# Paired one-hot loads and compares, and gather indices read from the source table, in a graph attention layer

### What does this kernel compute?

```python
xn = layernorm(x) * g1 + b1                       # x: 6250 x 256
q, k, v = xn @ Wq + bq, xn @ Wk + bk, xn @ Wv + bv   # 8 heads of 32
ep = edge_features @ We + be                      # 100000 edges x 64 -> 32
scores = sum_d(q[dst] * (k[src] + ep)) * 32**-0.5 * edge_weight
m = segment_max(scores, dst); ex = exp(scores - m[dst])
attn = ex / segment_sum(ex, dst)[dst]
out = segment_sum(attn * v[src], dst) @ Wo + bo
x1 = x + alpha * out
y = x1 + beta * (gelu(layernorm(x1) @ W1 + b1) @ W2 + b2)
return layernorm(x + y)                           # edges are sorted by dst
```

### What does the change do?

Relative rows of two groups come in one transfer, issued with the even group, into two neighbouring slots of the ring of one-hot buffers, under one of five semaphores in place of ten; its hold waits for one more transposition. VectorE compares both groups in one operation of 1,024 elements a partition, in the even group's turn. TensorE's waits count pairs. The `index` tile, the copy that filled it once a step and its semaphore are gone: each gather takes its index column from `src_item`.

```diff
--- before.py
+++ after.py
@@ -175,7 +175,6 @@
         identb = sb("identb", [P, P], bf16)
         ones = sb("ones", [P, P], fp32)
         minus = sb("minus", [1, H], fp32)
-        index = sb("index", [P, ROUND, SLOTS], i32)
         src_item = sb("src_item", [P, WIDE], i32)
         ews_item = sb("ews_item", [P, WIDE], fp32)
         keep = sb("keep", [P, ITEMS], fp32)
@@ -268,9 +267,8 @@
         s_kv = sem("kv_biased")
         s_kv_out = [sem(f"kv_stored{i}") for i in range(2)]
 
-        s_idx = sem("index_ready")
         s_in = [sem(f"rows_gathered{i}") for i in range(RING)]
-        s_rel = [sem(f"rel_rows_loaded{i}") for i in range(RING)]
+        s_rel = [sem(f"rel_rows_loaded{i}") for i in range(RING // 2)]
         s_ef = [sem(f"edge_features_loaded{i}") for i in range(ROUND)]
         s_fl = [sem(f"flags_loaded{i}") for i in range(ROUND)]
         s_fs = sem("flag_sums_loaded")
@@ -491,10 +489,10 @@
 
             def load_rel(it, c):
 
-                hold(sp, (s_hot_ps, number(it, c) - RING + 1))
-                sp.dma_start(hotT[:, c % RING, :, :].rearrange("p a e -> p (a e)"),
-                             rel_table[ds(number(it, c) * GROUP, GROUP), :].rearrange("a e -> (a e)")
-                             .partition_broadcast(P)).then_inc(s_rel[c % RING], 16)
+                hold(sp, (s_hot_ps, number(it, c) - RING + 2))
+                sp.dma_start(hotT[:, c % RING:c % RING + 2, :, :].rearrange("p c a e -> p (c a e)"),
+                             rel_table[ds(number(it, c) * GROUP, 2 * GROUP), :].rearrange("a e -> (a e)")
+                             .partition_broadcast(P)).then_inc(s_rel[c % RING // 2], 16)
 
             def load_features(it, c):
 
@@ -515,7 +513,8 @@
                 if not live(it, c):
                     return
                 name_tiles(it, c)
-                load_rel(it, c)
+                if c % 2 == 0:
+                    load_rel(it, c)
                 load_features(it, c)
                 if c % GROUPS == 0:
                     load_flags(it, c)
@@ -532,9 +531,9 @@
                     sp.wait_ge(s_tidx, 2)
                     sp.wait_ge(s_item, 2)
                     sp.wait_ge(s_tables_out, 16)
+                    load_rel(0, 0)
                     for c in range(2):
                         name_tiles(0, c)
-                        load_rel(0, c)
                         load_features(0, c)
                 for m in range(2 * (p - TURN - 4), min(2 * (p - TURN - 3), CCH)):
                     sp.dma_start(flag_table[m * P:(m + 1) * P, :], flags_out[:, m, :]).then_inc(s_tables_out, 16)
@@ -649,15 +648,14 @@
                 if not live(it, c):
                     return
                 for i in range(GROUP_ITEMS):
-                    hold(pool, (s_idx, step_of(it, c) + 1),
-                         (s_y, (number(it, c) - RING) * GROUP_ITEMS + i + 1))
+                    hold(pool, (s_y, (number(it, c) - RING) * GROUP_ITEMS + i + 1))
                     for half in range(HALVES):
                         a = i * HALVES + half
-                        j = c % GROUPS * GROUP + a
+                        j = number(it, c) * GROUP + a
                         pool.indirect_dma_start(
                             out=ring[:, c % RING, a, :], out_offset=None, in_=kv_table,
                             in_offset=bass.IndirectOffsetOnAxis(
-                                ap=index[:, c // GROUPS % ROUND, j:j + 1], axis=0)).then_inc(s_in[c % RING], 16)
+                                ap=src_item[:, j:j + 1], axis=0)).then_inc(s_in[c % RING], 16)
 
             walk(pool, group)
             gate(pool, 1)
@@ -954,7 +952,7 @@
                 if not live(it, c):
                     return
                 need(pe, s_prod, number(it, c) - 1)
-                need(pe, s_hotT, number(it, c) + 1)
+                need(pe, s_hotT, number(it, c) // 2 + 1)
                 for a in range(GROUP):
                     for part in range(3):
                         last = mm(queries_ps(c)[:, a, :], hotT[:, c % RING, a, :],
@@ -1316,18 +1314,12 @@
                     slot_table(p - TURN + 8)
 
 
-            def next_index(it, c):
-
-                if live_step(it, c):
-                    v.tensor_copy(index[:, c // GROUPS % ROUND, :], src_item[:, ds(step_of(it, c) * SLOTS, SLOTS)])\
-                        .then_inc(s_idx, 1)
-
             def onehots(it, c):
 
                 if not live(it, c):
                     return
-                dve.wait_ge(s_rel[c % RING], visits(it, c, RING) * 16)
-                hot = hotT[:, c % RING, :, :].rearrange("p a e -> p (a e)")
+                dve.wait_ge(s_rel[c % RING // 2], visits(it, c, RING) * 16)
+                hot = hotT[:, c % RING:c % RING + 2, :, :].rearrange("p c a e -> p (c a e)")
                 v.tensor_scalar(hot, hot, bcol[:, 0:1], None, ALU.is_equal).then_inc(s_hotT, 1)
 
             def add_edges(it, c):
@@ -1465,9 +1457,8 @@
                     subtract_maximum(it, first)
                 if g == 3:
                     scale_scores(it, c)
-                onehots(it, c + 2)
-                if g == 0:
-                    next_index(it, c + 2 * GROUPS)
+                if c % 2 == 0:
+                    onehots(it, c + 2)
 
             dve.wait_ge(s_tables_out, 16 * (CCH + 2))
             v.memset(link[0:1, 0], -BIG)
@@ -1476,11 +1467,8 @@
             dve.wait_ge(s_step, steps[0])
             v.memset(link[0:1, 1, 0, :, 0], -BIG)
             v.memset(link[0:1, 1, 1, :, LINK - 1], -BIG)
-            for s in range(2):
-                next_index(0, s * GROUPS)
             gate(dve, 0)
-            for c in range(2):
-                onehots(0, c)
+            onehots(0, 0)
             add_edges(0, 0)
             walk(dve, group)
             gate(dve, 1)
```

### Where does the old version spend its time?

One profiled execution on the slowest core, in us unless ns is written; L12 is line 12 of the kernel. 1 busy time (PEld: TensorE's weight loads), 2 busy tenths in 40 slices (PEclk: granted clock), 3 DMA queues, 4 the chain that ended last, 5 costly groups with the idle time before them and its releaser, 6 DMA issues. The chain is left out here.

```text
span 1980.4 us, 38735 instructions
## 1 busy us (share of the span) xinstructions
PE 1693.2 (85%) x9470; PEld 1262.4 (64%) x9470; DVE 1694.7 (86%) x3224; ACT 1192.1 (60%) x4658; POOL 1061.7 (54%) x1137
## 2 busy tenths in 40 slices
PE   6996888888888888888888888888886899999998
PEld 4553566666565666656566565555664688888886
DVE  6794999999999999999999999999995566666664
ACT  4662577777777777777777777777776122222222
POOL 4765766666666666666666666666650222222121
PEclk9997799999999999999999999999997899999999
DMA  6325887788887777887877788877871011001110
GB/s 206 111 95 191 243 237 226 230 227 230 231 233 225 224 229 225 235 233 227 240 225 231 226 233 229 228 223 222 229 218 59 22 33 33 29 25 33 33 33 27
DMA packets 208827, 341.16 MB, mean 172 GB/s; under 512 B 31239, under 2 KB 145173, under 8 KB 208613
## 3 DMA queue, kind: packets, MB, share of 16 engines
q0 software_dynamic: 70960, 235.73, 40.6%
q1 hardware_dynamic: 136117, 101.76, 17.7%
q10 hardware_dynamic: 1536, 1.21, 0.2%
HBM read 317.56 MB, written 21.02 MB: 171 GB/s over the span
## 5 line engine op out<-in xcount | busy, mean ns | idle before, releaser
L657 POOL DMA_INDIRECT sb_r_ring<-kv_table,sb_index x880 | 857.6, 975 | 447.0 <-issue 419.4
L703 ACT ACTIVATE sb_r_ring<-sb_r_ring,sb_r_tmp 128x33 f32<-128x33 f32 x3520 | 782.7, 310 | 5.9
L996 PE MATMUL ps<-sb_r_ring,sb_r_tmp 128*128 128x264 f32 x1760 | 512.3, 416 | 6.9 <-DVE sb_r_q L1436 3.1
L960 PE MATMUL ps<-sb_r_q,sb_r_tmp 128*128 x2640 | 356.4, 286 | 47.9 <-DVE sb_r_tmp L1331 24.3
L960 PEld LDWEIGHTS ps<-sb_r_q,sb_r_tmp 128*128 128x128 bf16 x2640 | 254.0, 102 | 153.5 <-issue 108.9
L996 PEld LDWEIGHTS ps<-sb_r_ring,sb_r_tmp 128*128 128x128 f32 x1760 | 313.1, 198 | 47.0 <-issue 13.7
L703 ACT ACTIVATE sb_r_tmp<-ps 1x256 f32<-1x256 f32 (+1 forms) x385 | 174.3, 453 | 267.0 <-PE ps L1004 121.2
L873 ACT ACTIVATE sb_r_ring<-ps,sb_cols 128x256 f32<-128x256 f32 x200 | 94.8, 474 | 344.0 <-PE ps L1106 344.0
L1339 DVE TENSOR_TENSOR sb_r_ring<-sb_r_ring,ps 128x1024 f32<-128x1024 f32 x220 | 267.7, 1217 | 15.9 <-DMA sb_r_ring<-kv_table,sb_index 15.8
L1349 DVE TENSOR_TENSOR sb_r_ring<-sb_r_ring,ps 128x1024 f32<-128x1024 f32 x220 | 267.2, 1214 | 0.0
L1357 DVE TENSOR_REDUCE sb_r_tmp<-sb_r_ring 128x32 f32<-128x1024 f32 x220 | 266.9, 1213 | 0.0
(11 more groups left out here) (144 smaller groups left out, 1791.4 us busy)
## 6 DMA issues: line engine op xcount, KB each, us to landing
sb_r_tmp<-rel_table SPq DMA_DIRECT2D x220, 128.0 KB
sb_r_tmp<-in_ef SPq DMA_DIRECT2D x440, 64.0 KB
sb_r_ring<-kv_table,sb_index POOLq DMA_INDIRECT x880
kv_table<-sb_r_ring SPq DMA_DIRECT2D x50, 260.0 KB, 2.1
sb_r_tmp<-flag_table SPq DMA_DIRECT2D x55, 128.0 KB, 5.1
sb_r_ring<-in_x SPq DMA_DIRECT2D x5, 1280.0 KB, 10.0
sb_r_ring<-in_x SPq DMA_DIRECT2D x25, 256.0 KB, 2.9
out<-sb_r_ring SPq DMA_DIRECT2D x25, 256.0 KB, 2.2
```

The costliest lines, as they stand in the source:

```text
L657: pool.indirect_dma_start(out=ring[:, c % RING, a, :], out_offset=None, in_=kv_table, in_offset=bass.IndirectOffsetOnAxis(ap=index[:, c // ...
L703: return nc.scalar.activation(out, in_, ACT.Copy, **kw)
L960: last = mm(queries_ps(c)[:, a, :], hotT[:, c % RING, a, :], part_of(blocks[c % 2 * GROUP_ITEMS + a // HALVES], part), start=(part == 0), ...
L996: last = mm(bank(6 + i, ROW), hot32[:, c % 2, a, :], ring[:, c % RING, a, D:KV], start=(half == 0), stop=(half == HALVES - 1))
```

### How fast was the old version?

| what | value |
|---|---|
| median of 3 runs (lowest, highest) | 1984.23 us (1983.28, 1984.66) |
| the profiled execution, its own time | 1982.23 us |
| its span in the trace | 1980.4 us |

### Did it help?

Run time went down by 1.1%.

| | before | after |
|---|---|---|
| median, us (lowest, highest) | 1984.45 (1983.28, 1984.93) | 1963.46 (1961.97, 1964.46) |
| ratio of the times, 95% interval | | 0.9894 (0.9877 to 0.9912) |
| span of the profiled execution, us | 1980.4 | 1961.2 |
| VectorE busy, us, whole span | 1694.7 | 1678.9 |

The medians stand 21.0 us apart, which the interval makes 17.5 to 24.4 us; the two profiled executions stand 19.2 us apart. The forecast was 15 us.

What follows compares the result with a forecast made beforehand. The prediction took VectorE's back-to-back instructions to bound the edge stage. Index copies (4.4 us) and compares (11 us) together save about 15 us: 1984 - 15 = 1969 us, 8 in 10 between 1961 and 1976.

Steps and rivals of the forecast that it cites:

- VectorE sets the end of the edge stage, so what it loses comes off the time: Edge stage, 215 to 1560 us: VectorE, busy 1295 of 1345 us, issues back to back; work removed there shortens the time.
- The index copy costs 0.08 us each, not the listed 184 ns; 4.4 us in all: VectorE, once a step: removing 55 index copies at 0.08 us from start to next start saves 4.4 us.
- The wide compare saves 0.1 us a pair, 11 us: VectorE: 110 compares of 1024 replace 220 of 512, saving the fixed part once a pair, taken as 0.1 us, 11 us.
- the bounds of 0.08 and 0.14 us: Saving per compare pair on VectorE: 0.08 us as a 16-element copy takes (9 us), or 0.14 us (15 us).
- GpSimd's lost wait for the copies gives nothing: GpSimd, off the path: it loses its wait for the index copies, with no saving counted.
- The load is off the path and helps slightly, through earlier features: SyncE's loads after the link scans: one-hot rows no longer precede features TensorE finds late, 22.1 us in all; helps slightly.
- The way to a slower kernel: SyncE: even groups' features queue behind the paired load; 0.5 us late in each of 55 steps gives about 1997 us; slower: 0.04.
- its two terms: VectorE's savings in the edge stage: 4.4 us from the index copies and 11 us from the compares.

### Why was the prediction right, and the one step that missed?

The main cause: in the edge stage VectorE's instructions stand nearly back to back (it is idle for 49.0 of 1349.0 us before and 48.1 of 1332.5 us after), and the change takes 15.6 us of their time away, of the 19.2 us by which the profiled executions differ. Counted from each start to the next, without idle time, the compares fell from 57.7 us (220 of 512 elements) to 46.3 us (110 of 1,024), and the 55 index copies, 4.2 us, are gone. Changed alone, the two parts add up: without the index copy and with single compares the kernel took 4.8 us less than before (ratio 0.9976), with the pairing and the index copy kept 14.3 us less (ratio 0.9928); 19.1 us together, where the whole change gave 21.0 us by the medians, with an interval of 17.5 to 24.4 us.

- **VectorE sets the end of the edge stage, so what it loses comes off the time.** Right. Its waits for gathers were 1.8 us before and 2.5 us after, from 215 to 1560 us. Work put on VectorE that nothing waits for, four copies of 16 columns a step, made the changed kernel 16.7 us slower by the ratios; the start times charge those copies with 16.4 us.
- **The index copy costs 0.08 us each, not the listed 184 ns; 4.4 us in all.** Right. The listed time overlaps its neighbours. The sum over the trace is 4.2 us.
- **The wide compare saves 0.1 us a pair, 11 us.** Right: 11.4 us over 110 pairs, 0.10 us each. That the mean comes so close to the value taken between the bounds of 0.08 and 0.14 us is in part luck. Two narrow compares take 2 x 0.26 us from start to next start; 73 of the 110 wide ones take 0.39 to 0.40 us, which saves 0.13 us, and 37 take 0.43 to 0.58 us, which the forecast did not foresee. At the medians, 261 and 396 ns, 512 more elements cost 135 ns; if a compare's time grows in proportion to the elements added, an estimated 126 ns of it are fixed. So the fixed part is larger than the 0.08 us of a copy of 16 columns. The Trainium skill, "VectorE: DVE Perf Modes", section "The TRN2 errata — SBUF-src ops pay a fixed extra latency per instruction", states that one large tile pays this latency once and many small ones pay it each; the trace agrees, with 505 ns listed for one compare of 1,024 against 2 x 347 ns. The section "The perf-mode tier table (the rule you actually need)" of the same page puts a bf16 `tensor_scalar` in SBUF at four elements a cycle; at that page's 0.96 GHz 512 more elements would take an estimated 133 ns, and the trace has 135 ns between the medians.
- **GpSimd's lost wait for the copies gives nothing.** Right. With the copy and that wait put back VectorE waited for gathers as long as without, 17.1 against 17.2 us from 185 to 1490 us.
- **The load is off the path and helps slightly, through earlier features.** This step missed, though the total did not show it. The features did come in time (TensorE's wait fell from 22.1 to 0.8 us), but a kernel with the paired load, single compares and no index copy gained 4.8 us (3.0 to 6.5), of which the copies are 4.2, so this was worth nothing that can be seen. What the load does is another thing: the wide compare needs the odd group's rows a whole group earlier than the narrow compare did. With the wide compare and loads one group at a time the kernel took 2146.73 us, 8.2% more than before the change, with VectorE waiting 158.7 us for relative rows, because the rows of a step's last group stood in SyncE's order behind its wait for VectorE's scans of the links between slots. With two separate transfers issued together, ahead of that wait, it took 1965.47 us. The paired load is a condition of the gain, by its place in SyncE's order; the forecast did not ask when the pair's second half had to be there.
- **The way to a slower kernel: features queue behind a paired load that waits for one more transposition.** That wait came (SyncE spends 151.5 us in it), but it ends early enough; features were late by 0.8 us in all.

About 3.6 us of the 19.2 us are not in the compares and copies: 2.0 lie ahead of the first compare, 0.9 are less idle time of VectorE in the edge stage, 0.1 are in its other instructions there, and 0.6 lie behind the last added item. No cause was shown for them. The first compare starts between 174.6 and 177.5 us in the seven traces, and at 174.9 with the index copies put back, so that 2 us there are within what such executions differ by. The forecast of 15 us stands below the interval of the measured gain, 17.5 to 24.4 us; its two terms are found in the trace at their size, and what the medians show beyond them is open. That the medians differ by 21.0 us and the profiled executions by 19.2 us is within the spread of single executions (2.5 us after the change).

### What carries over to other kernels?

On an engine that runs back to back, price an instruction by the distance from its start to the next start, not by its listed duration, and leave out the time for which the engine waits ahead of that next start: 0.08 us for a copy listed at 184 ns, and 15.6 us for the copies and compares together, where the forecast had 15. In the compares of the kernel before, one such wait would have counted 9.8 us too much. Merging two operations into the earlier one's turn moves the deadline of the second one's data forward by a turn; follow the load of that data through its own queue's order, above all past waits that it stands behind. Here that one line in the order was worth 180 us between two kernels with the same work on VectorE.

### What did the runs show of the hardware that had not been expected?

With each stall of VectorE, TensorE lost its clock as well. In the kernel with the wide compare and loads one group at a time, TensorE stood idle for 3.27 us before the query product, and the 12 multiplications then took 2.74 us instead of 1.47 us five microseconds later:

```profile
917.05 2.74 PE L957 MATMUL ps<-sb_r_q,sb_r_tmp 128*128 x12 [3.27 <-DVE sb_r_tmp L1323]
...
922.69 1.47 PE L957 MATMUL ps<-sb_r_q,sb_r_tmp 128*128 x12
```

The same kernel in short stretches (length; busy us of TensorE, its weight loads, VectorE, ScalarE and GpSimd with instruction counts; the granted clock; DMA share; GB/s):

```profile
906.00:913.00 7.00, 5.44 (x36) 3.90 (x37) 6.90 (x13) 4.52 (x17) 5.13 (x6) 1.00 0.74 203
913.00:917.00 4.00, 0.75 (x4) 0.17 (x2) 1.00 (x4) 3.21 (x16) 2.34 (x3) 0.62 0.88 230
917.00:920.00 3.00, 2.95 (x16) 2.25 (x17) 3.00 (x5) 0.00 (x0) 0.00 (x0) 0.50 1.00 278
...
924.00:928.00 4.00, 4.00 (x29) 3.27 (x27) 4.00 (x7) 2.94 (x13) 3.35 (x3) 1.00 0.68 188
```

The granted clock was 1.00 (2.4 GHz) ahead of the stall, fell during it, stood at 0.50 (1.2 GHz) in the 3 us behind it and was back at 1.00 after 924 us. At all 54 waits of the compare in this kernel it is 0.50 from 1 to 3.5 us after the start of the compare that was late and 1.00 from 8 to 12 us after it. From 215 to 1560 us its mean was 0.86 there, 0.95 in the kernel before and 0.96 in the changed one.

A wide compare is slower when it starts at a certain distance behind a gather of GpSimd. Of the 37 wide compares of the changed kernel that take more than 0.42 us to the next start, 35 start 0.54 to 0.69 us after GpSimd began the issue of a gather, and none of the other 73 does. With the two rows loaded by separate transfers it is 40 of 42, and again none of the rest. One such place in the changed kernel, GpSimd and VectorE:

```profile
811.79 0.95 POOL L655 DMA_INDIRECT sb_r_ring<-kv_table,sb_src_item  x1 [0.30 <-issue]
...
812.46 0.52 DVE L1323 TENSOR_SCALAR sb_r_tmp<-sb_r_tmp,sb_bcol 128x1024 bf16<-128x1024 bf16 x1
812.90 0.41 DVE L1416 TENSOR_TENSOR sb_r_q<-sb_r_q,sb_r_tmp 128x264 f32 x1
```

What in the gather slows the compare was not shown.
